# Moving the normalising of the odd heads' attention rows from GpSimd to ScalarE

**Trace summary.** The page is one execution under the profiler, slowest core; times in us unless marked ns, Lnnn a source line. Parts: engine busy times, 40 slices in busy tenths (PEclk is TensorE's granted clock), DMA queues, the critical chain, the costliest instruction groups (busy, mean ns, idle before and its releaser), DMA issues.

```text
span 1477.7 us, 30176 instructions
## 1 busy us (share of the span) xinstructions
PE 1252.8 (85%) x8674; PEld 1037.2 (70%) x8675; DVE 919.7 (62%) x2305; ACT 723.7 (49%) x1864; POOL 751.8 (51%) x614
## 2 busy tenths in 40 slices
PE   2819999999368999999999999999865549999997
PEld 2817888888346767677676777777645438888886
DVE  6483444444348787777777787877757554444443
ACT  3423333433246666666666666666623333333332
POOL 7705677776124343434343434344428416777775
PEclk9999999999679999999999999999995559999999
DMA  8543444444463416060432406051016434444444
GB/s 286 183 125 59 72 75 77 72 74 67 129 152 83 105 43 144 1 165 18 123 61 72 112 24 160 0 148 24 1 57 187 130 123 66 72 75 75 74 72 58
DMA packets 95364, 134.71 MB, mean 91 GB/s; under 512 B 17296, under 2 KB 61072, under 8 KB 95312
## 3 DMA queue, kind: packets, MB, share of 16 engines
q1 hardware_dynamic: 62912, 78.95, 20.7%
q0 software_dynamic: 27264, 37.82, 15.9%
q10 hardware_dynamic: 5136, 17.30, 3.8%
HBM read 72.16 MB, written 61.88 MB: 91 GB/s over the span
## 4 chain that ended last, share of the span: by engine, by line
PE 64%; DVE 16%; ACT 7%; issue 6%; DMA 3%; POOL 2%; POOLq 0%; SPq 0%; ACTq 0%; DVEq 0%; PEldq 0%
PE psum L73 14%; PE psum L75 12%; PE psum L74 12%; PE psum L1327 6%; ACT p_rows L1131 5%; DVE negmax L1222 5%; PE psum L677 4%; PE psum L1339 4%; PE psum L1266 3%; PE psum L604 3%; PE psum L671 2%; PE psum L597 2%; DVE p_rows L1155 2%; PE psum L1274 2%; DVE xf L577 1%
## 5 line engine op out<-in xcount | busy, mean ns | idle before, releaser
L1155 POOL TENSOR_SCALAR p_rows<-p_rows,factor 128x128 f32<-128x128 f32 (+3 forms) x256 | 273.4, 1086 | 412.6 <-DVE factor L1231 412.6
L1131 ACT ACTIVATE p_rows<-psum,negmax 128x512 f32<-128x512 f32 (+3 forms) x512 | 263.3, 534 | 126.1 <-DVE negmax L1222 126.1
L1222 DVE TENSOR_REDUCE negmax<-psum 128x1 f32<-128x512 f32 (+3 forms) x512 | 209.4, 481 | 51.3 <-PE psum L1274 51.3
L701 ACT ACTIVATE h<-psum 128x512 f32<-128x512 f32 x142 | 84.8, 597 | 317.8 <-PE psum L75 317.8
L727 DVE TENSOR_TENSOR xt_lo<-psum,xt_hi 128x256 fp32r<-128x256 f32 x142 | 60.3, 425 | 253.1 <-ACT xt_hi L705 249.8
L415 POOL DMA_INDIRECT xg<-moe_xf,ids x142 | 140.2, 987 | 123.0 <-DVE ids L583 68.9
L1327 PE MATMUL psum<-ident,p_rows 128*128 128x128 f32 x1280 | 165.7, 278 | 26.0 <-ACT p_rows L1131 22.9
L1327 PEld LDWEIGHTS psum<-ident,p_rows 128*128 128x128 f32 x1280 | 146.7, 142 | 42.8 <-ACT p_rows L1131 22.4
L73 PE MATMUL psum<-w_hi,ht_lo 128*128 x568 | 170.8, 301 | 0.2
L74 PE MATMUL psum<-w_lo,ht_hi 128*128 x568 | 158.9, 280 | 0.0
L75 PE MATMUL psum<-w_hi,ht_hi 128*128 x568 | 158.7, 279 | 0.0
(11 more groups left out here) (168 smaller groups left out, 2812.9 us busy)
## 6 DMA issues: line engine op xcount, KB each, us to landing
staged<-in_w ACTq DMA_DIRECT2D x32, 512.0 KB, 3.9
q_rows<-q_rows_d SPq DMA_DIRECT2D x64, 192.0 KB, 5.1
k_rows<-k_rows_d SPq DMA_DIRECT2D x64, 192.0 KB, 5.6
q_rows_d<-xn_or_qk SPq DMA_DIRECT2D x45, 256.0 KB
moe_xf<-xf SPq DMA_DIRECT2D x16, 512.0 KB, 4.4
k_rows_d<-qk_hi SPq DMA_DIRECT2D x30, 256.0 KB
x_rows<-in_x SPq DMA_DIRECT2D x4, 1024.0 KB, 14.0
x_after_first<-x_rows SPq DMA_DIRECT2D x4, 1024.0 KB, 8.8
```

The costliest lines, as they stand in the source:

```text
L1131: last = act.activation(m.rows_of(h)[:, IN_ROWS[i]:IN_ROWS[i] + (i + 1) * P], s[:, AT_QUERY[i]:AT_QUERY[i] + (i + 1) * P], ACT.Exp, bias=m ...
L1155: last = eng.tensor_scalar(m.rows_of(h)[:, cut], m.rows_of(h)[:, cut], m.factor[h % 2][:, i:i + 1], None, ALU.mult)
L1222: dve.tensor_reduce(m.negmax[:, i, h % GH:h % GH + 1], s[:, AT_QUERY[i]:AT_QUERY[i] + (i + 1) * P], AX.X, ALU.max, negate=True).then_inc(s ...
```

**Starting point.**

| | PE | VectorE | ScalarE | GpSimd |
|---|---|---|---|---|
| busy, whole span (us) | 1252.8 | 919.7 | 723.7 | 751.8 |
| busy of 200 us, 620 to 820 us (in attention) | 188.29 | 155.78 | 132.00 | 83.20 |
| busy of 200 us, 820 to 1020 us (in attention) | 189.98 | 154.07 | 131.04 | 83.18 |

**Task.**

```python
scores = jnp.einsum('bhqd,bhkd->bhqk', q, k) / scale
causal = jnp.triu(jnp.ones((T, T), dtype=bool), k=1)
scores = jnp.where(causal, jnp.asarray(-jnp.inf, scores.dtype), scores)
attn = jax.nn.softmax(scores, axis=-1)
ctx = jnp.einsum('bhqk,bhkd->bhqd', attn, v)
out = ctx.transpose(0, 2, 1, 3).reshape(B, T, HEADS * D_V)
return out @ Wo
```

**Patch.** The multiplication of the odd heads' rows (`normal` of an odd head) goes from GpSimd's list to ScalarE's, as four activations (Copy, with a scale for each partition). In ScalarE's list the step stands after `high` (the copy of a context block) and before `copy` of the even head. GpSimd keeps the power of the layer norm.

```diff
@@ Attention.pool, walk @@
                     pool.tensor_tensor(m.rstd[:], m.var[:], self.c.minus_half[:, 0:TB], ALU.pow)\
                         .then_inc(self.rstd_ready, 1)
-                elif kind == "normal" and a[1] % 2:
-                    pool.wait_ge(self.factor_ready[1], SLOTS * b + (a[1] // 2 + 1))
-                    pool.sem_inc(self.c.waited, 1)
-                    self.normalise(pool, a[1]).then_inc(self.normal[1], 1)
@@ Attention.scalar, walk @@
+                elif kind == "normal" and a[1] % 2:
+                    _, h = a
+                    act.wait_ge(self.factor_ready[1], SLOTS * b + (h // 2 + 1))
+                    for i in range(TB):
+                        cut = slice(IN_ROWS[i], IN_ROWS[i] + (i + 1) * P)
+                        last = act.activation(m.rows_of(h)[:, cut], m.rows_of(h)[:, cut], ACT.Copy,
+                                              scale=m.factor[1][:, i:i + 1])
+                    last.then_inc(self.normal[1], 1)
                 elif kind == "copy":
```

**Effect.** New time over old: 1.075, so slower.

The changed kernel takes 1591.51 us (median of four executions, 1586.34 to 1593.37) against 1480.78 us for the kernel before on the same chip: a ratio of 1.075, 95% interval 1.0709 to 1.079. It is slower by about 111 us. The profiled executions have spans of 1588.1 and 1477.7 us.

What follows compares the result with a forecast made beforehand. No single engine but a loop through TensorE, VectorE and ScalarE, about 10.2 us per pair of heads, was taken to set attention's pace. Scores 1.1 us later over 64 pairs add 71 us to near 1482: 1553 us, range 1528 to 1580.

Steps and rivals of the forecast that it cites:

- GpSimd's normalising is off the loop, and freeing it brings nothing: In attention, an odd head's rows are done microseconds before their turn, so taking 273.4 us from GpSimd frees nothing awaited.
- The new work stands on the loop and ScalarE's idle third doesn't take it in: On ScalarE before the even head's copy: little of 62.4 us idle time is usable, as the work needs VectorE's reciprocal first.
- The rival: TensorE's queue, not the copy, spaces the pairs and ScalarE's idle third absorbs the work: near 1482 us; within 0.5% given 3%.
- Four instructions of about 1.5 us: The added ScalarE activations, 1280 columns in all: 1.7 us, less about 0.1 us per overlap, so about 1.5 us a pair.
- 1.1 us a pair from six pairs, 71 us in all, and nothing of it won back: Scores in attention start 0.8 to 1.4 us later, 1.1 on average; over 64 pairs 71 us, with no recovery expected.
- TensorE will still be busy for most of the stage, and its clock should hold: In attention, TensorE stays busy enough to keep its clock; no time was added for a fall.

**Why the prediction was right in direction and too low.**

Main cause of the measured outcome, 111 us slower: the change put four activations, 1.92 us of ScalarE a pair, between two steps of the loop that spaces the pairs, ahead of the copy that frees PSUM for the next scores. With the same activations moved behind that copy the kernel took 1482.97 us, 0.5% over the kernel before instead of 7.5%. Of the 115.8 us that attention grew by, about 83 us (an average of 1.32 us for each of the 63 steps from pair to pair) are the later copy. The rest, about 32 us, is TensorE's clock, which fell in the new idle time: with TensorE kept busy in the gaps by matmuls that nothing reads, 32.5 us went from attention, 28 us of them in pairs where the clock had fallen.

- **GpSimd's normalising is off the loop, and freeing it brings nothing.** Right for the time of the kernel, but not because GpSimd held up nobody. Nothing waited for its rows; but while it normalised, VectorE's layer norm instructions took 650 ns instead of 407 ns, and with the activations behind the copy the one pair of a sequence that has them was 0.96 us shorter than before. The pairs behind it were longer again, so GpSimd's 273.4 us brought next to nothing.
- **The new work stands on the loop and ScalarE's idle third doesn't take it in.** Right. ScalarE is busy for 53% of the span, and yet TensorE's idle time before the scores rose from 14.1 to 108.7 us. The rival, in which TensorE's own queue spaces the pairs and the time stays near 1482 us, didn't happen; it holds for one pair in eight, where the copy had ended 0.63 us ahead of the scores, behind other work of TensorE.
- **Four instructions of about 1.5 us.** Mis-sized: they took 1.92 us, and the copy started 1.83 us after they did. The sum is also loose in itself: 1.7 us less 0.1 us at each of three or four overlaps is 1.3 to 1.4 us, not 1.5. The estimate went by copies without a scale from memory. At the same shape of 128x512 the copy of the values takes 599 ns and the scaled one 708 ns; at 128x128 the scaled one takes 403 ns, where the estimate has 0.26 us. The Trainium skill ("ScalarE: Activation LUTs", What ACT_TABLE_LOAD costs) says that each operand of one value a partition adds about 93 ns. The rows come near it with 109 ns, though they are not a clean pair: the copy of the values reads PSUM and the scaled one SBUF.
- **1.1 us a pair from six pairs, 71 us in all, and nothing of it won back.** Too low by the term above: 1.32 us a pair at full clock, 83 us. Seven of the eight pairs of a sequence grew by 1.1 to 1.7 us; one grew by only 0.1 us, so there most of it was won back. That little of the idle time can be used because of the reciprocal was right: with the activations scaling by ones, so that they need not wait for the reciprocal, the pairs come 0.60 us late instead of 1.32, and the kernel took 1532.17 us. The wait alone, put into the kernel before with no work behind it, left the time at 1475.43 us against 1475.47.
- **"TensorE will still be busy for most of the stage, and its clock should hold."** This step failed, and it alone puts the time outside the range. The first half was true (84% busy, from 94%), the conclusion not: the mean granted clock of attention fell from 0.99 to 0.95, and at least 16 pairs took about 1.7 us more each. The prediction put this term at nothing; it was about 32 us. With the idle time filled by useless turns the clock was at 0.99 again, and the kernel took 1551.93 us, inside the predicted range.

With the two sizes set right the sum is 83 us for the later copy and 32 us for the clock, less 5 us outside attention, whose cause is open: 110 us, as the two spans differ.

**What to carry to other kernels.**

An engine's idle share doesn't say that it can take work: ask where in its list the idle time stands, what ends it, and whether the inputs of the new work are there when it begins. The same 1.92 us cost 7.5% ahead of the copy that frees a buffer and 0.5% ahead of an engine's longest wait. An engine that nobody waits for can still slow another while it works: compare the same instruction with it and without it. When a change makes new idle time on TensorE, price the clock as well, and test it by filling the gap with work that nobody reads.

**What the runs showed of the hardware.**

- With idle time of 1.3 to 1.7 us ahead of the scores in each pair of 11 to 13 us, and TensorE busy for 84% of the stage, its clock fell from 2.4 to 1.2 GHz again and again (mean granted clock 0.95); with the gaps filled by ten turns of 1.25 us in all, the falls were gone between the second and the seventh sequence (0.99). The kernel before, busy for 94%, had one fall in its second to seventh sequences.
- ScalarE's copy of 128x512 with a scale that is read for each partition took 708 ns, the one without it 599 ns (from SBUF and from PSUM).
- VectorE's layer norm instruction of 128x256 took 407 to 409 ns in the kernels without GpSimd's normalising and 649 to 650 ns in those with it.
- The same multiplication of rows took 1086 ns a piece on GpSimd and 553 ns on ScalarE on average. The slower engine was the right one for it here: nobody waited for its rows, and what it cost VectorE was 1 us in one pair of a sequence.
